# Attention scores from two float32r parts, two heads in the row halves of the array, in 512-column pieces

### What does this kernel compute?

```python
xn = layernorm(x)                                # x: (4, 1024, 256), float32
qkv = einsum('bsd,ed->bse', xn, w_qkv) + b_qkv   # 16 heads of 16 dimensions
scores = einsum('bhqd,bhkd->bhqk', q, k) / sqrt(16) + causal
s = einsum('bhqk,bhkd->bhqd', softmax(scores), v) @ w_out.T + b_out
# mixture of experts on xn: 8 experts of 96 features, top 2, softmax of the two router scores
g = silu(sum_e weight_e * (silu(xn @ w_gate_e.T) * (xn @ w_up_e.T)) @ w_down_e.T)
out = x + s * g
```

### What was edited?

Queries and keys are kept as two float32r parts instead of three bfloat16 parts, so three products of parts (48 rows, and 2 for the shift) make a score. Two heads of a quad lie in the lower and the upper 64 partitions of a stack, and their score matmuls follow each other in the two row halves of the array. A step is now 512 columns of two heads, 18 steps a quad instead of 20, every step 1024 columns wide for ScalarE. The value matmuls of a piece are 512 columns wide (less where a piece joins two key tiles) and issued for four heads in every second step. GpSimd masks both heads of a step in one instruction, and pieces without a diagonal block are not masked. The second pair of stacks shares memory with the experts' hidden features, and its first load of a batch comes after the last expert outputs.

```diff
-Q_PART = (0, 0, 1, 1, 0, 2)
-K_PART = (0, 1, 0, 1, 2, 0)
+Q_PART = (0, 0, 1)
+K_PART = (0, 1, 0)
 PAIRS = len(Q_PART)
 SROWS = PAIRS * HD
 KROWS = SROWS + 2
+HALF = P // 2
+SIDES = 2
+LOADS = 2 * PAIRS * SIDES + 2 * SIDES
...
-TILES = (((0, 0),), ((1, 0), (7, 896)), ((2, 0), (6, 768)), ((3, 0),), ((4, 0), (5, 512)))
-NTILE = len(TILES)
-PV_LAG = QUAD + 2
-def width(j):
-    return S - j * P
-def tile_width(tile):
-    j, c = tile[-1]
-    return c + width(j)
+CHUNKS = (((0, 0, 512, 0),),
+          ((0, 512, 1024, 0),),
+          ((1, 512, 1024, 0),),
+          ((1, 128, 512, 0), (7, 896, 1024, 384)),
+          ((2, 512, 1024, 0),),
+          ((2, 256, 512, 0), (6, 768, 1024, 256)),
+          ((3, 512, 1024, 0),),
+          ((3, 384, 512, 0), (5, 640, 1024, 128)),
+          ((4, 512, 1024, 0),))
+NCHUNK = len(CHUNKS)
+STEPS = 2 * NCHUNK
+DIAGONALS = tuple(tuple(col for j, q0, _, col in chunk if q0 == j * P) for chunk in CHUNKS)
+PV_LAG = 2
...
-            qk_parts = sb("qk_parts", [P, 3, QKF, S], BF16, region)
-            qk = [qk_parts[:, n] for n in range(3)]
+            qk_parts = sb("qk_parts", [P, 2, QKF, S], F32R, region)
+            qk = [qk_parts[:, n] for n in range(2)]
         with ExitStack() as region:
             heads = sb("heads", [P, NQ, S], F32, region)
-        ctx.enter_context(nc.sbuf_tensor("keep_qk", [P, 3, QKF, S], BF16))
-        q_stack = [sb(f"q_stack{i}", [KROWS, QUAD, S], BF16) for i in range(2)]
-        k_stack = [sb(f"k_stack{i}", [KROWS, QUAD, S], BF16) for i in range(2)]
+        with ExitStack() as region:
+            raw = sb("raw", [P, 2 * QKF * S], F32, region)
+        ctx.enter_context(nc.sbuf_tensor("keep_qk", [P, 2, QKF, S], F32))
+        q_stack, k_stack = [sb("q_stack0", [P, 2, S], F32R)], [sb("k_stack0", [P, 2, S], F32R)]
+        with ExitStack() as region:
+            q_stack.append(sb("q_stack1", [P, 2, S], F32R, region))
+            k_stack.append(sb("k_stack1", [P, 2, S], F32R, region))
+        with ExitStack() as region:
+            products = sb("products", [P, 3, KD, S], BF16, region)
+        with ExitStack() as region:
+            hid_hi = sb("hid_hi", [P, SLOTS, CH], F32R, region)
+        ctx.enter_context(nc.sbuf_tensor("keep_stack", [P, 4, S], F32))
...
-                            sp.wait_ge(qk_mid, QKF * NC)
+                        if quad == 1:
+                            sp.wait_ge(down_ready, NT)
                         if quad >= 2:
-                            sp.wait_ge(score_ready, NTILE * QUAD * (quad - 1))
-                        f, r = quad * QUAD * HD // P * 2, quad * QUAD * HD % P
-                        from_ = slice(r, r + QUAD * HD)
-                        for n in range(PAIRS):
-                            at = slice(n * HD, (n + 1) * HD)
-                            sp.dma_start(q_stack[quad % 2][at], qk[Q_PART[n]][from_, f, :]).then_inc(stack_loaded[quad % 2], 16)
-                            sp.dma_start(k_stack[quad % 2][at], qk[K_PART[n]][from_, f + 1, :]).then_inc(stack_loaded[quad % 2], 16)
+                            sp.wait_ge(score_ready, STEPS * (quad - 1))
+                        i, f, r = quad % 2, quad // 2 * 2, quad % 2 * HALF
+                        qs, ks = q_stack[i].bitcast(F32), k_stack[i].bitcast(F32)
+                        for side in range(SIDES):
+                            from_ = slice(r + side * HALF // 2, r + (side + 1) * HALF // 2)
+                            for n in range(PAIRS):
+                                at = slice(side * HALF + n * HD, side * HALF + (n + 1) * HD)
+                                sp.dma_start(qs[at], qk[Q_PART[n]][from_, f, :].bitcast(F32)).then_inc(stack_loaded[i], 16)
+                                sp.dma_start(ks[at], qk[K_PART[n]][from_, f + 1, :].bitcast(F32)).then_inc(stack_loaded[i], 16)
+                            if i:
+                                at = slice(side * HALF + SROWS, side * HALF + KROWS)
+                                sp.dma_start(ks[at], k_stack[0][at].bitcast(F32)).then_inc(stack_loaded[i], 16)
                         if quad == 0:
                             sp.wait_ge(mid_split, 1)
-                        for n in range(2):
-                            sp.dma_start(q_stack[quad % 2][SROWS + n:SROWS + n + 1],
-                                         shift[n][quad * QUAD * NT:(quad + 1) * QUAD * NT]).then_inc(stack_loaded[quad % 2], 16)
+                        for side in range(SIDES):
+                            rows_of = slice((2 * quad + side) * 2 * NT, (2 * quad + side + 1) * 2 * NT)
+                            for n in range(2):
+                                at = side * HALF + SROWS + n
+                                sp.dma_start(qs[at:at + 1], shift[n][rows_of].bitcast(F32)).then_inc(stack_loaded[i], 16)
...
-                    load_stack(1)
...
+                            load_stack(1)
...
                     def scores(n):
-                        g, h = divmod(n, QUAD)
-                        quad, tile = divmod(g, NTILE)
+                        g, p = divmod(n, 2)
+                        quad, chunk = divmod(g, NCHUNK)
                         qs, ks = q_stack[quad % 2], k_stack[quad % 2]
                         if n < 2:
                             pe.wait_ge(hid_done, NC * NF)
                         else:
                             pe.wait_ge(exp_done, n - 1)
-                        for j, col in TILES[tile]:
-                            c0, end = col, col + width(j)
-                            while c0 < end:
-                                c1 = min(end, (c0 // CH + 1) * CH)
-                                q0 = j * P + c0 - col
-                                last = nc.tensor.matmul(ps[:, 2 * (n % 2) + c0 // CH, c0 % CH:c0 % CH + c1 - c0],
-                                                        ks[:, h, j * P:(j + 1) * P], qs[:, h, q0:q0 + c1 - c0],
+                        for j, q0, q1, col in CHUNKS[chunk]:
+                            for side in range(SIDES):
+                                at = slice(side * HALF, side * HALF + KROWS)
+                                last = nc.tensor.matmul(ps[:, 2 * (n % 2) + side, col:col + q1 - q0],
+                                                        ks[at, p, j * P:(j + 1) * P], qs[at, p, q0:q1],
                                                         start=True, stop=True)
-                                c0 = c1
                         last.then_inc(score_ready, 1)
-                    def weigh_values(n):
-                        g, piece = divmod(n, QUAD)
-                        quad, tile = divmod(g, NTILE)
-                        if piece == 0:
-                            pe.wait_ge(mask_done, QUAD * (g + 1))
-                        if tile == 0 and piece == 0 and quad == 0:
+                    def weigh_values(g):
+                        quad, chunk = divmod(g, NCHUNK)
+                        pe.wait_ge(exp_done, 2 * (g + 1))
+                        if DIAGONALS[chunk]:
+                            pe.wait_ge(mask_done, masks_before(g + 1))
+                        if chunk == 0 and quad == 0:
                             pe.wait_ge(ffn_done, NT)
-                        if tile == 0 and piece == 0 and quad >= 2:
+                        if chunk == 0 and quad >= 2:
                             pe.wait_ge(heads_done, 2 * (quad - 1))
-                        for j, q0, q1, c0 in pieces(TILES[tile])[piece]:
+                        for j, q0, q1, c0 in CHUNKS[chunk]:
                             for h in range(QUAD):
+                                side, p = divmod(h, 2)
                                 last = nc.tensor.matmul(ps[VW * h:VW * (h + 1), 4 + 2 * (quad % 2) + q0 // CH, q0 % CH:q0 % CH + q1 - q0],
                                                         values[:, j, quad * QUAD + h, :],
-                                                        prob_slot(g * QUAD + h)[:, c0:c0 + q1 - q0],
-                                                        start=(j == 0 and q0 % CH == 0), stop=(tile == NTILE - 1),
+                                                        prob_slot(2 * g + p)[:, side, c0:c0 + q1 - q0],
+                                                        start=(j == 0 and q0 % CH == 0), stop=(chunk == NCHUNK - 1),
                                                         tile_position=(0, VW * h), skip_group_check=True)
-                        if piece == QUAD - 1:
-                            last.then_inc(pv_done, 1)
+                        last.then_inc(pv_done, 1)
                     general = pe.value_load(exact[:], min_val=0, max_val=1)
                     for quad in range(NQ):
-                        pe.wait_ge(stack_loaded[quad % 2], 16 * (2 * PAIRS + 2) * (quad // 2 + 1))
+                        pe.wait_ge(stack_loaded[quad % 2], loads_of(quad % 2, quad // 2 + 1))
                         with pe.If(general):
                             row_maxima(quad)
```

(141 more changed lines are left out.)

63 lines of the change are left out of this document (36 added, 27 removed).

### What did one profiled run look like?

The page is one execution under the profiler, slowest core; times in us unless marked ns, Lnnn a source line. Parts: engine busy times, 40 slices in busy tenths (PEclk is TensorE's granted clock), DMA queues, the critical chain, the costliest instruction groups (busy, mean ns, idle before and its releaser), DMA issues. The chain is left out here.

```text
span 762.2 us, 16230 instructions
## 1 busy us (share of the span) xinstructions
PE 709.3 (93%) x6184; PEld 434.8 (57%) x6184; DVE 339.9 (45%) x872; ACT 453.6 (60%) x670; POOL 305.8 (40%) x676
## 2 busy tenths in 40 slices
PE   0699999999969999999978999999997999999998
PEld 0577873333957686333576778333386768633358
DVE  6878530400747941320276772040065884123027
ACT  3453259888425327999735324888942532699973
POOL 9553234444325323444344323444432632344434
PEclk9999999999989999999998999999998999999999
DMA  7006531660214271561110644067021337156212
GB/s 244 0 7 82 68 74 26 78 70 2 76 41 60 27 85 57 74 77 22 48 67 6 84 54 87 9 79 86 2 71 46 53 34 86 56 68 78 28 25 89
DMA packets 33907, 44.35 MB, mean 58 GB/s; under 512 B 5747, under 2 KB 20725, under 8 KB 33797
## 3 DMA queue, kind: packets, MB, share of 16 engines
q1 hardware_dynamic: 33796, 42.94, 34.3%
HBM read 13.04 MB, written 4.19 MB: 23 GB/s over the span
## 5 line engine op out<-in xcount | busy, mean ns | idle before, releaser
L855 ACT ACTIVATE probs<-ps 128x1024 f32<-128x1024 f32 (+2 forms) x208 | 194.9, 951 | 19.5 <-PE ps L679 10.1
L679 PE MATMUL ps<-q_stack,k_stack 98*128 98x512 bf16 (+3 forms) x768 | 179.5, 330 | 4.4 <-ACT probs L855 4.4
L1129 POOL TENSOR_SCALAR_AFFINE_SELECT probs<-probs 128x128 f32<-128x128 f32 x352 | 97.1, 296 | 121.7 <-ACT probs L855 121.3
L1029 DVE COPY heads<-ps 128x512 f32<-128x512 f32 x32 | 22.1, 690 | 261.3 <-PE ps L698 254.2
L698 PE MATMUL ps<-probs,values 128*32 128x256 f32 (+5 forms) x2016 | 122.9, 336 | 0.0
L679 PEld LDWEIGHTS ps<-q_stack,k_stack 98*128 98x128 bf16 x768 | 49.2, 97 | 121.1 <-issue 77.0
L1119 POOL TENSOR_TENSOR hid_lo<-hidden,hid_hi 128x512 fp32r<-128x512 f32 x48 | 63.6, 1325 | 136.2 <-ACT hid_hi L805 136.2
L855 ACT ACTIVATE more_probs<-ps 128x1024 f32<-128x1024 f32 (+2 forms) x112 | 101.5, 917 | 13.1 <-PE ps L679 8.9
L797 ACT ACTIVATE act_gate<-ps 128x512 f32<-128x512 f32 x48 | 28.6, 597 | 84.0 <-PE ps L263 84.0
L1129 POOL TENSOR_SCALAR_AFFINE_SELECT more_probs<-more_probs 128x128 f32<-128x128 f32 x160 | 44.5, 292 | 82.3 <-ACT more_probs L855 81.6
L698 PEld LDWEIGHTS ps<-probs,values 128*32 128x32 f32 x2016 | 42.7, 108 | 57.3 <-issue 52.9
(11 more groups left out here) (147 smaller groups left out, 1340.9 us busy)
## 6 DMA issues: line engine op xcount, KB each, us to landing
q_stack<-qk_parts SPq DMA_DIRECT2D x96, 128.0 KB, 5.6
k_stack<-qk_parts SPq DMA_DIRECT2D x96, 128.0 KB, 6.1
tokens<-in_x SPq DMA_DIRECT2D x5, 1024.0 KB, 5.7
res<-in_x SPq DMA_DIRECT2D x4, 1024.0 KB, 5.6
out<-res SPq DMA_DIRECT2D x16, 256.0 KB, 2.2
raw<-in_w_qkv SPq DMA_DIRECT2D x1, 768.0 KB, 7.2
raw<-in_w_gate SPq DMA_DIRECT2D x1, 768.0 KB, 7.7
raw<-in_w_up SPq DMA_DIRECT2D x1, 768.0 KB, 9.0
```

What stands on the lines that cost most here:

```text
L679: last = nc.tensor.matmul(ps[:, 2 * (n % 2) + c0 // CH, c0 % CH:c0 % CH + c1 - c0], ks[:, h, j * P:(j + 1) * P], qs[:, h, q0:q0 + c1 - c0] ...
L855: nc.scalar.activation(prob_slot(n)[:, 0:w], pair[:, 0:w], ACT.Exp).then_inc(exp_done, 1)
L1129: last = nc.gpsimd.affine_select(out=diagonal, in_=diagonal, compare_op=ALU.is_ge, fill=0.0, base=0, pattern=[[1, P]], channel_multiplier=-1)
```

### What were the times without the change?

| | before |
|---|---|
| time, median of 3 (lowest to highest) | 762.08 us (761.78 to 763.81) |
| the profiled execution: time, span | among the three above (761.78 to 763.81 us), 762.2 us |
| TensorE (PE) matmuls busy | 709.3 us, 93% |
| ScalarE (ACT) busy | 453.6 us, 60% |
| GpSimd (POOL) busy | 305.8 us, 40% |
| VectorE (DVE) busy | 339.9 us, 45% |
| exponentials L855, in two buffers | x208 951 ns, x112 917 ns |
| score matmuls L679 | x768, 179.5 us busy |
| value matmuls L698, in two buffers | x2016 and x1056, 122.9 and 64.9 us busy |
| loads of q_stack and k_stack | x96 each, 128 KB, 5.6 and 6.1 us from issue to landing |

### What was predicted before the run?

TensorE paces attention before, ScalarE after. From 762 us, minus 29 for the quads, plus 12 for the load wait, minus 2 for the dropped third part: 743, with restart losses 745 us, between 731 and 766; faster 0.79.

### What happened to the run time?

The edit saved 2.8% of the run time.

The kernel takes 741.07 us (median of 4 runs, 739.95 to 742.69) where the kernel before takes 762.75 us (4 runs of the same series): ratio 0.9719, 95% interval 0.9697 to 0.9741, some 21 us faster. The forecast was 745 us, between 731 and 766. The profiled execution has a span of 739.8 us.

A forecast was written before the change was run, and what follows sets the result against it.

The forecast's parts named there:

- What bounds attention: In attention's quads, TensorE paces before the change; after it ScalarE does, 1.9 us for two steps against TensorE's 1.55 us.
- The pace of a quad: In attention, a quad takes 17.7 us, not ScalarE's floor of 17.1, as the long value group leaves little slack.
- The saving: In attention, a quad falls from 19.5 to 17.7 us: 1.8 us saved, times 16 quads, 29 us.
- The late load: Behind each batch's first quad, the second stack, loadable only after the last expert output, costs 3 us per batch, 12 us.
- an unsized loss behind waits: TensorE restarting after waits loses some time, which moves the sum from 743 to 745 us.
- Outside attention: Dropping the third part's eight ScalarE copies and eight GpSimd subtractions per batch saves 0.5 us per batch, 2 us.
- The other side: In attention, row halves run one after the other: two steps 2.25 us, a quad 20.2, kernel 783 us; slower 0.16.

### Why the predicted time was right, and where its terms were off

**What bounds attention.** Predicted: TensorE paces before, ScalarE after. Right: before, TensorE was busy without a pause in each batch's second to fourth quad (a quad is four heads' attention); after, ScalarE works 17.1 to 17.4 us of a steady quad's 17.9. The main cause of the 21 us saved (762.75 to 741.07) is that two heads' score matmuls run at once in the two row halves: with both put into one half, the kernel took 764.4 us, against 726.4 us with the halves, and attention 84.1 against 73.9 us per batch. In both of these kernels the second load of a batch was left out and TensorE's clock stayed up in attention; in the first, seven matmuls without use in an earlier wait of TensorE held it there. The Trainium skill ("TensorE: Matmul & The Clock Gate", "Part 3: Packing small matmuls — row/col tiling") has matmuls in different row groups run at the same time; by that rule a pair costs about what one of its matmuls does, and the trace agrees, with 0.28 us in two halves and 0.56 us in one.

**The pace of a quad.** Predicted 17.7 us, from ScalarE's 0.95 us per exponential and something for the long value group. The steady quads took 17.9 us. Predicted for TensorE: 1.55 us in two steps. This was too low, it is 1.70 us: a pair of score matmuls takes 0.28 us only where another pair follows; with a value group (the value matmuls of four heads) behind it, it takes 0.43 us. It did no harm, as ScalarE's two steps take 1.84 us. But that change-over, and the two groups of 256 columns that take 1.14 us where one of 512 takes 0.99, are why the wide group is good: with groups of 256 columns in every step TensorE needs 2.00 us for two steps and the kernel took 731.9 us against 726.4 us (both without the second load and with the clock up).

The saving was mis-sized at its other end. The prediction took a quad before for 19.5 us, the length of a window that it had read; from first exponential to first exponential it was 20.5 us. So a steady quad saved 2.5 us and not 1.8, but the first quad of a batch, in which the experts' outputs are worked off as well, only 0.7 us (20.9 against 20.3 us with the late load left out). In all, attention without the late load saved 33.5 us (82.3 against 73.9 us per batch), where 29 us had been booked.

**The late load.** Predicted: a wait of 3 us per batch, 12 us. The cost was 4.3 us, 17.4 us in all (attention 78.3 us per batch, 73.9 with the load left out, kernel 726.4 us), and only 2.4 us of the 4.3 are the wait. The rest is the clock, which the prediction had only as an unsized loss behind waits: in the first batch TensorE stood still for 1.8 us, then ran at 0.50 (1.2 GHz) for some 7 us; in the others it stood for 2.1 to 2.8 us and ran low for 3, 3 and 10 us. With ten matmuls without use in the wait the clock stayed at 1.00 and the kernel took 735.1 us. Attention as a whole: predicted 29 - 12 = 17 us saved, measured 16.1 us. That these two agree is luck: the gain was 4.5 us larger than booked and the late load 5.4 us dearer, and the two misses nearly cancel.

**Outside attention.** This is the term with the largest miss for its size: predicted 2 us, measured 6.3 us between the profiled spans, of which 2.9 us lie ahead of the first exponential, 3.0 us between the attentions and 0.4 us behind. Some 2 us of it are most likely chance: the clock fell to 0.50 for 3 us in the set-up of the profiled execution before and stayed up in that of the changed kernel. In six further kernels with the changed kernel's set-up the first exponential came at 106.2 and 106.4 us where the clock stayed up and at 108.5 to 109.9 us where it fell. Against the kernel with the second load left out, in whose set-up it fell for as long, the kernel before spent 4.2 us more outside attention. The prediction argued that TensorE hardly waits there. It hardly waits in the kernel before (1.7 us for VectorE's products), but with the third part's work put back on the changed kernel the time was 756.1 us, 15 us more, some 11 us in runs with the same mean clock: that work holds up VectorE, and its products hold up TensorE, 12.2 us in the whole profiled execution against 2.7. So beside float32r parts the work is worth more than was saved. A product of these parts takes VectorE 1.21 us where that of the bfloat16 parts took 0.69 us; that the wider products took back the rest fits these numbers, but no run shows it, nor what the work cost in the kernel before.

**The other side.** Predicted as the strongest way to lose: the halves run one after the other, 20.2 us a quad, 783 us. With the clock up, a steady quad in one half took 20.1 to 20.2 us. With the late load's 14.6 us put back on its 764.4 us, that kernel would come to some 779 us by estimate, so the mechanism was well sized. But the changed kernel with only that altered took 1004.5 us: TensorE's clock fell early in attention and stayed at half. The prediction's range of losses did not have this, nor that value groups of half the width would have ended at 924 us.

### What carries over to other kernels?

Count a change from serial to concurrent small matmuls by what paces the stage afterwards: here TensorE's two steps fell below ScalarE's, and ScalarE's equal 1024-column steps then set the gain. Read a stage's length from one event to the same event of the next round, not from a window laid over it. Matmuls of different kinds that alternate pay a change-over each time (0.15 us here), so few wide groups beat many narrow ones as long as the consumer has a buffer to work on. A wait of 1.4 to 2.8 us on TensorE can cost as much again through the clock, or, as behind the 1.4 us ahead of value groups of 256 columns, far more: look at the granted clock behind every new wait, and if the wait can't be taken away, put harmless matmuls in it (5.6 us of 741 us here). And before two profiles are subtracted, see whether the clock fell in the same stretches of both.

### What did the runs show of the hardware?

The clock can stay low for a whole stage although TensorE shows no idle time in it. With both score matmuls of a pair in one row half, or with value groups of 256 columns, it fell to 0.50 (1.2 GHz) 7 to 9 us into each attention of the profiled executions, behind a wait of 1.4 us for the expert outputs, and stayed there for 116 to 137 us; attention then took 141 and 123 us per batch, and the kernels 1004.5 and 923.9 us. The changed kernel has the same wait and kept its clock; behind its later waits of 1.8 to 2.8 us it came back to 1.00 after 3 to 10 us. Seven matmuls in the wait ahead of the first value group, with the second load left out as well, kept the clock at 1.00 through attention in both cases, and the kernels took 764.4 and 731.9 us. The Trainium skill ("TensorE: Matmul & The Clock Gate", "What's actually happening") has the clock follow how busy TensorE has been; by that rule both runs should have recovered within the first quad, and the traces disagree: windows with TensorE busy for all of 20 us stand at 0.50. The same page ("Seeing it yourself") tells of a clock seen stuck for more than 50 us, at a quarter of full speed; the stretches here are longer and stand at half, and the matmuls bear the level out (1.87 us for a value group of 512 columns that takes 0.99 us at full clock). What distinguishes these kernels' work from the changed kernel's, which recovered with its pairs in two halves and its groups 512 columns wide, was not settled, nor was it tried which of the two additions held the clock.

Of VectorE and GpSimd, the one that began first kept its pace, and the other stood. VectorE's product of 1024 float32 columns took 1.21 us alone and 1.65 us where it began with 0.57 us of a GpSimd subtraction to go; where it began 0.03 us ahead of a subtraction it took 1.22 us, and the subtraction 2.34 us in place of 1.27. The Trainium skill ("GPSIMD Engine Reference", "1. Specifications") has the two engines share their interfaces to SBUF when VectorE reads two inputs from it; these durations agree with that.
